# A two-layer transformer kernel: load layout, order of the first splits, waits at the FFN, and the last residual

## The edit

- The host lays out W_qkv, W_out and x in the order in which a partition reads them, so that each load is one contiguous run per partition; each piece has its own staging buffer.
- In the first q product the terms with the low part of the weights come before those with the low part of x. ScalarE and VectorE split the first weight piece before x of group 0, and 5 instead of 8 filler matmuls follow the first transposes.
- The FFN engines no longer wait for `setup`. TensorE waits for the last split of a weight (`wait_read`) and of x (`xl_done`) instead.
- The last tile's residual is added on TensorE, as identity times x into the bank of the down product; VectorE's statistics and normalise read that bank.

```diff
...
 EPS = 1e-5
+QUARTERS = ((0, 0, 1), (0, 1, 2), (0, 2, 3), (0, 3, 4), (1, 0, 1), (1, 1, 2), (1, 2, 3), (1, 3, 4), (2, 0, 2), (2, 2, 4))
+def in_loads(w_qkv):
+    i = w_qkv.shape[1] // 3
+    chunks = w_qkv.reshape(DC, P, 3, i).transpose(2, 1, 0, 3)
+    return np.concatenate([chunks[of, :, :, first * i // 4:last * i // 4].ravel() for of, first, last in QUARTERS])
+def in_halves(w_out):
+    inner, d = w_out.shape
+    return np.ascontiguousarray(w_out.reshape(2, inner // P // 2, P, d).transpose(0, 2, 1, 3)).reshape(inner, d)
+def by_partition(x):
+    b, n, d = x.shape
+    return np.ascontiguousarray(x.reshape(b * n // GT, TILES, P, d).transpose(0, 2, 1, 3)).reshape(b, n, d)
 class At:
...
     for n, ((lh, _), (rh, _)) in enumerate(terms):
         nc.tensor.matmul(out, lh, rh, start=n == 0, stop=False)
+    stationary_low()
+    for (_, ll), (rh, _) in terms:
+        nc.tensor.matmul(out, ll, rh, start=False, stop=False)
     moving_low()
-    for (lh, _), (_, rl) in terms:
-        nc.tensor.matmul(out, lh, rl, start=False, stop=False)
-    stationary_low()
-    for n, ((_, ll), (rh, _)) in enumerate(terms):
-        ins = nc.tensor.matmul(out, ll, rh, start=False, stop=n == len(terms) - 1)
+    for n, ((lh, _), (_, rl)) in enumerate(terms):
+        ins = nc.tensor.matmul(out, lh, rl, start=False, stop=n == len(terms) - 1)
     return ins
...
     assert IC == PAIRS
     GROUPS_ALL = len(X)
     BLOCKS_ALL = GROUPS_ALL * BLOCKS
-    x_v = x.rearrange("(n t p) d -> n p t d", t=TILES, p=P)
+    x_v = x.rearrange("(n p t) d -> n p t d", t=TILES, p=P)
     with ExitStack() as ctx:
         def sb(name, shape, dt=FP32, at=ctx):
             return at.enter_context(nc.sbuf_tensor("a_" + name, shape, dt))
...
         with ExitStack() as early:
-            staged = [sb(f"staged{i}", [P, DC, INNER], at=early) for i in range(3)]
+            pieces = [(i, first * INNER // 4, last * INNER // 4) for i, first, last in QUARTERS]
+            staged = [sb(f"staged{k}", [P, DC, last - first], at=early) for k, (_, first, last) in enumerate(pieces)]
             staged_o = sb("staged_o", [P, IC, D], at=early)
         AO = [sb("att_h", [P, IC, P], FP32R), sb("att_l", [P, IC, P], FP32R)]
         E = [[sb(f"probs{b}{k}", [P, QUAD, 2 * W]) for k in range(2)] for b in range(2)]
...
-        PIECES = [(i, first * INNER // 4, last * INNER // 4)
-                  for i, first, last in ((0, 0, 1), (0, 1, 2), (0, 2, 3), (0, 3, 4), (1, 0, 1), (1, 1, 2), (1, 2, 3), (1, 3, 4), (2, 0, 2), (2, 2, 4))]
-        parts = [tuple(w[:, :, first:last] for w in (staged[i], Wq[i][0], Wq[i][1])) for i, first, last in PIECES]
+        parts = [(staged[k][:],) + tuple(w[:, :, first:last] for w in Wq[i]) for k, (i, first, last) in enumerate(pieces)]
         O_PARTS = len(parts)
         parts += [tuple(w[:, half * IC // 2:(half + 1) * IC // 2, :] for w in (staged_o, Wo[0], Wo[1])) for half in range(2)]
-        w_v = w_qkv.rearrange("(c p) n -> p c n", p=P)
-        o_v = w_out.rearrange("(c p) n -> p c n", p=P)
-        sources = [w_v[:, :, i * INNER + first:i * INNER + last] for i, first, last in PIECES]
-        sources += [o_v[:, half * IC // 2:(half + 1) * IC // 2, :] for half in range(2)]
+        ends = [D * sum(last - first for _, first, last in pieces[:k]) for k in range(len(pieces) + 1)]
+        sources = [w_qkv[a:b].rearrange("(p c n) -> p c n", p=P, c=DC) for a, b in zip(ends, ends[1:])]
+        o_v = w_out.rearrange("(a p c) n -> a p c n", a=2, p=P)
+        sources += [o_v[half] for half in range(2)]
         def pieces_used(kind, n):
             i = "qkv".index(kind)
             end = (n % 2 + 1) * INNER // 2 if kind == "v" else (n + 1) * INNER // 4
-            return next(k + 1 for k, (of, first, last) in enumerate(PIECES) if of == i and end <= last)
+            return next(k + 1 for k, (of, first, last) in enumerate(pieces) if of == i and end <= last)
         scoreB = [bank(f"score{k}") for k in range(2)]
         transB = [bank(f"trans{k}") for k in range(2)]
...
                 act.wait_ge(q_proj, 4 * GROUPS_ALL)
                 phases.highs(act)
+            high(0)
             fill(At(0), "x", 0)
-            high(0)
             high(1)
             high(2)
             fill(At(0), "q", 0)
...
                 dve.wait_ge(projected, at.after(2, t + 1))
                 nc.vector.tensor_tensor(X[at.n][:, t, :], outB, X[at.n][:, t, :], ALU.add).then_inc(added, 1)
+            low(0)
             fill(At(0), "x", 0)
-            low(0)
             low(1)
             low(2)
             low(3)
...
                                                        X[at.n][:, t, c * P:(c + 1) * P], ident[:])
                     last.then_inc(xT_done, 1)
                     if first:
-                        keep_busy(nc, spare, ident, 8)
+                        keep_busy(nc, spare, ident, 5)
                     return
                 if first and i == 1:
                     pe.wait_ge(xh_done, 1)
...
         hB = ctx.enter_context(nc.psum_tensor("d_hT", [P, 2, 512], FP32))
         outB = ctx.enter_context(nc.psum_tensor("d_down", [P, 512], FP32))
+        last_sum = xB[:, 0:D]
         hplus = sem("hplus")
         hscaled, hrounded = sem("hscaled"), sem("hrounded")
         added, stated, aggregated, varied = carried.added, carried.stated, carried.aggregated, carried.varied
...
                 ins.then_inc(hT_done, 1)
-            def down_chunks(at, chunks, lows):
+            def down_chunks(at, chunks, lows, out, first):
                 high, low = hT[at.b]
                 for c in chunks:
-                    nc.tensor.matmul(outB[:, 0:D], high[:, c, :], W2[0][:, c, :], start=(c == 0), stop=False)
+                    nc.tensor.matmul(out, high[:, c, :], W2[0][:, c, :], start=(first and c == 0), stop=False)
                 for c in chunks:
-                    nc.tensor.matmul(outB[:, 0:D], high[:, c, :], W2[1][:, c, :], start=False, stop=False)
+                    nc.tensor.matmul(out, high[:, c, :], W2[1][:, c, :], start=False, stop=False)
                 pe.wait_ge(hl_out, lows)
                 for c in chunks:
-                    ins = nc.tensor.matmul(outB[:, 0:D], low[:, c, :], W2[0][:, c, :], start=False, stop=(c == FC - 1))
+                    ins = nc.tensor.matmul(out, low[:, c, :], W2[0][:, c, :], start=False, stop=(c == FC - 1))
                 return ins
             def down(at):
                 pe.wait_ge(hT_out, at.after(1, 1))
                 wait_earlier(pe, added, at.since(1, 0, EARLIER))
-                down_chunks(at, range(FC), at.after(1, 1)).then_inc(multiplied, 1)
+                down_chunks(at, range(FC), at.after(1, 1), outB[:, 0:D], True).then_inc(multiplied, 1)
+            def last_input():
+                pe.wait_ge(xl_done, END.after(1, 1))
+                nc.tensor.matmul(last_sum, ident[:], X[LAST], start=True, stop=False)
             def gate_up_half(part, a):
                 inputs.gate_up(pe, END, part, [a])
...
             def down_half(a):
                 pe.wait_ge(hT_out, END.after(1, 1 + a))
-                pe.wait_ge(added, END.since(1, 0, EARLIER))
-                ins = down_chunks(END, HALF_CHUNKS[a], END.after(1, 1 + a))
+                ins = down_chunks(END, HALF_CHUNKS[a], END.after(1, 1 + a), last_sum, False)
                 if a == 1:
                     ins.then_inc(multiplied, 1)
-            pe.wait_ge(setup, 1)
+            w.wait_read(pe, w.JOBS - 1)
+            pe.wait_ge(xl_done, At(inputs.AHEAD - 1).after(1, 1))
             x_transposes(At(2))
             gate_up(At(1))
             x_transposes(At(3))
...
             down(At(4))
             h_transposes(At(6))
             down(At(5))
+            last_input()
             down(At(6))
             h_transposes_half(0)
             h_transposes_half(1)
...
                 act.wait_ge(hidden, END.after(1, 0))
                 nc.scalar.activation(gate[:, a, :], guB[:, a, 0:HALF], ACT.Silu).then_inc(gated, 1)
-            act.wait_ge(setup, 1)
             gates(At(0))
             inputs.steps(act, At(4))
             inputs.high(act, At(2), xB)
...
                 b = at.b
                 dve.wait_ge(rooted, at.since(1, 1, EARLIER))
                 dve.wait_ge(finished, at.after(1, 0))
-                nc.vector.tensor_scalar(X[at.n], X[at.n], mv[b][:, 0:1], rstd[b][:], ALU.subtract, ALU.mult).then_inc(finished, 1)
-            dve.wait_ge(setup, 1)
+                nc.vector.tensor_scalar(X[at.n], last_sum, mv[b][:, 0:1], rstd[b][:], ALU.subtract, ALU.mult).then_inc(finished, 1)
+            def last_statistics():
+                dve.wait_ge(multiplied, END.after(1, 1))
+                dve.wait_ge(aggregated, END.since(1, 0, EARLIER))
+                nc.vector.bn_stats(stats[:], last_sum).then_inc(stated, 1)
             inputs.largest(dve, At(6))
             inputs.scale(dve, At(6))
             h_up(At(0))
...
             statistics(At(6))
             aggregate(At(6))
```

(7 more changed lines are left out.)

## The computation

```python
x = L0_attn_x                                                    # (16, 512, 256) f32
x = _layernorm(x + _L0_attn_ref(x, w_qkv, w_out), axis=-1)       # 16 heads of 64, window 64
x = _layernorm(x + _L0_ffn_ref(x, theta, phi, theta_noise, phi_noise), axis=-1)
x = _layernorm(x + _L1_attn_ref(x, ...), axis=-1)
x = _layernorm(x + _L1_ffn_ref(x, w_gate, w_up, w_down), axis=-1)

def _L0_attn_ref(x, w_qkv, w_out):
    qkv = x @ w_qkv                                              # (256, 3072)
    q, k, v = jnp.split(qkv, 3, axis=-1)
    ...
    return out @ w_out                                           # (1024, 256)

def _L1_ffn_ref(x, w_gate, w_up, w_down):
    gate = fp4_linear(x, w_gate)                                 # both sides rounded to FP4, blocks of 16
    y = fp4_linear(x, w_up)
    h = jax.nn.silu(gate) * y
    return fp4_linear(h, w_down)
```

## Baseline

| what | before |
|---|---|
| time, median of 3 runs | 339.87 us (lowest 339.82) |
| profiled execution: time, span of the slowest core | 340.2 us, 338.4 us |
| spans of the 8 cores | 335.7 to 338.4 us |
| TensorE matmul (PE) busy | 320.1 us, 95% |
| VectorE (DVE) busy | 290.0 us, 86% |
| ScalarE (ACT), GpSimd (POOL) busy | 243.0 us (72%), 197.1 us (58%) |
| loads of W_q and W_k, 8 of 256 KB | 7.9 us from issue to landing |
| loads of x, 4 of 256 KB | 10.0 us from issue to landing |

### Profiler output for the unedited kernel

How to read it: one execution, slowest core, us unless ns; L and a number is a source line. 1 busy time by engine, 2 the same in 40 slices (tenths; PEclk the granted TensorE clock), 3 DMA queues, 4 the chain that set the end, 5 groups by cost and what they waited for, 6 DMA issues and landing times. The chain is left out here.

```text
span 338.4 us, 10255 instructions; the slowest of 8 cores (335.7 to 338.4 us)
## 1 busy us (share of the span) xinstructions
PE 320.1 (95%) x3957; PEld 286.6 (85%) x3957; DVE 290.0 (86%) x672; ACT 243.0 (72%) x793; POOL 197.1 (58%) x247
## 2 busy tenths in 40 slices
PE   7799999999999999999899899999999898999984
PEld 5788989899889988988786778878787788999983
DVE  1489998778899878987788997898999889999995
ACT  2655698586576688997568999999899955444443
POOL 5003431714515767593485597985899986756733
PEclk9799999999999999999999999999999999999999
DMA  6983217400032050300011010002002000000002
GB/s 155 305 275 73 68 19 240 95 2 3 2 64 65 13 176 17 79 2 4 0 25 41 2 40 11 4 2 65 2 4 49 3 0 2 1 2 0 17 31 78
DMA packets 13438, 17.22 MB, mean 51 GB/s; under 512 B 1616, under 2 KB 11344, under 8 KB 13008
## 3 DMA queue, kind: packets, MB, share of 16 engines
q1 hardware_dynamic: 13392, 16.59, 18.7%
HBM read 10.03 MB, written 1.05 MB: 33 GB/s over the span
## 5 line engine op out<-in xcount | busy, mean ns | idle before, releaser
L406 POOL TENSOR_TENSOR a_probs<-a_probs,a_inv 128x512 f32<-128x512 f32 x32 | 35.2, 1106 | 77.3 <-DVE a_inv L691 77.1
L476 ACT ACTIVATE a_probs<-a_scores,a_negmax 128x128 f32<-128x128 f32 x128 | 49.9, 396 | 8.1 <-DVE a_negmax L687 7.9
L1920 ACT ACTIVATE c_probs<-c_scores,c_negmax 128x128 f32<-128x128 f32 x128 | 49.9, 397 | 0.7 <-DVE c_negmax L2118 0.7
L1772 POOL TENSOR_TENSOR c_probs<-c_probs,c_inv 128x512 f32<-128x512 f32 x32 | 33.0, 1046 | 11.6 <-DVE c_inv L2129 11.5
L502 ACT COPY a_probsT<-a_trans 128x512 f32<-128x512 f32 x32 | 18.2, 587 | 10.6 <-PE a_trans L1049 9.1
L1920 ACT ACTIVATION_READ_ACCUMULATOR c_probs<-c_scores,c_negmax 128x1 f32 x128 | 24.9, 194 | 0.0
L476 ACT ACTIVATION_READ_ACCUMULATOR a_probs<-a_scores,a_negmax 128x1 f32 x128 | 24.7, 193 | 0.0
L215 DVE TENSOR_TENSOR a_scores<-a_score,masks 128x512 f32<-128x512 f32 x32 | 21.6, 678 | 3.0 <-ACT a_probs L476 2.1
L221 DVE TENSOR_TENSOR c_scores<-c_score,masks 128x512 f32<-128x512 f32 x32 | 21.6, 676 | 0.9 <-PE c_score L2600 0.3
L2118 DVE TENSOR_REDUCE c_negmax<-c_scores 128x4 f32<-128x512 f32 x32 | 21.6, 677 | 0.2
L687 DVE TENSOR_REDUCE a_negmax<-a_scores 128x4 f32<-128x512 f32 x32 | 21.4, 677 | 0.3
(11 more groups left out here) (333 smaller groups left out, 1199.6 us busy)
## 6 DMA issues: line engine op xcount, KB each, us to landing
a_v_shifted<-a_v SPq DMA_DIRECT2D x6, 512.0 KB, 5.5
a_staged<-L_attn_w_qkv SPq DMA_DIRECT2D x8, 256.0 KB, 7.9
c_v_shifted<-c_v SPq DMA_DIRECT2D x12, 128.0 KB, 2.3
x<-L_attn_x SPq DMA_DIRECT2D x4, 256.0 KB, 10.0
a_staged<-L_attn_w_qkv SPq DMA_DIRECT2D x2, 512.0 KB, 9.4
a_staged_o<-L_attn_w_out SPq DMA_DIRECT2D x2, 512.0 KB, 10.4
out<-x SPq DMA_DIRECT2D x8, 128.0 KB, 1.7
d_rows<-L_ffn_w_down SPq DMA_DIRECT2D x1, 704.0 KB, 8.8
```

Of the source, the lines that this page charges most:

```text
L406: nc.gpsimd.tensor_tensor(e[:], e[:], inv[:, j % 2, k, :].unsqueeze(2).to_broadcast([P, QUAD, 2 * W]), ALU.mult).then_inc(normed, 1)
L476: last = nc.scalar.activation(E[j % 2][k][:, u, :], Sm[k][:, u, :], ACT.Exp, bias=negmax[:, k, u:u + 1], accum_out=sums[:, j % 2, k, u:u + 1])
L1772: nc.gpsimd.tensor_tensor(e[:], e[:], inv[:, j, k, :].unsqueeze(2).to_broadcast([P, QUAD, 2 * W]), ALU.mult).then_inc(normed, 1)
L1920: last = nc.scalar.activation(E[j][k][:, u, :], Sm[k][:, u, :], ACT.Exp, bias=negmax[:, k, u:u + 1], accum_out=sums[:, j, k, u:u + 1])
```

## On the chip

Change in run time: -0.31%.

The kernel takes 338.66 us (median of 8 runs, 338.57 to 339.04) against 339.72 us before (median of 8): a ratio of 0.9969, 95% interval [0.9959, 0.9979]. It is faster by 1.1 us, 0.3%, where 4.0 us had been forecast.

What follows compares the result with a forecast made beforehand. The prediction took TensorE, held by weight loads, to bound the start and VectorE the FFN. It summed 3.2 us (start), 0.5 us (seam) and 0.3 us (end) to 4.0 us, giving 335.9 us, range 333.7 to 338.6 us.

Steps and rivals of the forecast that it cites:

- The start: Start of the kernel, TensorE bound by weight loads: idle 1.9, clock 0.8 and earlier x 0.5 us, together 3.2 us.
- The idle of 1.9 us before the second product of q: Start: TensorE's 1.90 us idle while ScalarE waits for the second piece of W_q; all 1.9 us counted as gain.
- The clock, 1.5 us of slow steps: Start, after the idle: 17 matmuls step by 0.210 us, losing about 1.5 us; half, 0.8 us, counted as gain.
- The earlier x: Start: longer load runs should bring the inputs forward; an estimated 0.5 us for x.
- the rival that the prediction named for the slower side: Start: x waits about 0.6 us, 12 more matmuls cost 0.09 us extra each: 341.6 us; slower by over 2%: 0.02.
- The seam: Seam to the FFN: VectorE waits 0.90 us for GpSimd's memset; an estimated 0.5 us comes back.
- The end: Kernel end: the 0.42 us residual leaves the chain, the last normalise meets ScalarE's of tile 6; 0.3 us comes back.
- That the gain of the start reaches the end: Whole kernel: TensorE is busy for 95% of the span, so nearly all of the start's 3.2 us should reach the end.

## Looking back

### Why the prediction was wrong

The change made the kernel faster by 1.1 us (ratio 0.9969 [0.9959, 0.9979]) and not by 4.0 us. The main cause is that the start gives about 1 us and not 3.2 us: TensorE's second product of q hangs on the second piece of W_q, and the new loads bring that piece only 0.7 us earlier. With the new loads alone the kernel before got to 0.9959 and 0.9964 of its time in two sets of runs, 1.2 to 1.4 us, and its median core (the median span of the 8 cores) came 0.55 and 0.93 us earlier. The prediction was in four steps.

**The start, forecast at 3.2 us: this step failed.** It was worked out from one core. Its three terms:

- *The idle of 1.9 us before the second product of q, taken whole.* 1.90 us is the longest of the eight cores; the median is 1.0 us. And it did not go: after the change the median idle is 0.7 us in one trace and 1.0 us in another. What came earlier is the first product (6.50 us before, 5.72 and 5.61 us after) and with it the second (9.54 us before, 8.65 and 8.86 us after): 0.7 to 0.9 us, where the terms for the idle and for x add up to 2.4 us. The second product needs the second weight piece, which ScalarE took up at 7.9 us before and at 7.2 us after. An earlier first product is of no use by itself: with 8 filler matmuls instead of 5 it starts 0.9 us later and the second starts no later. Part of the piece's delay is the traffic of pieces that nobody needs yet: with the third piece and all behind it held back until x had landed, it was taken up at 6.6 us. On a core of the whole change, 164 GB/s over the first 7.2 us are 1.18 MB, of which x and the two first pieces are 0.79 MB. What sets the rest of the delay stays open.
- *The clock, 1.5 us of slow steps, half of it counted.* The spell at clock 0.5 (1.2 GHz) belonged to core 2 of the trace of before; the other seven cores had none. In two sets of runs of before, a core at a mean clock of 0.995 or less, which is what core 2 had, was the slowest in 8 of 29 and 9 of 22 executions, and those took 340.5 and 340.0 us against 338.9 and 338.6 us. After the change it came up again (337.0 us on one core, the others 334.2 to 335.6 us). When TensorE was made to wait longer before the second product, median idle 1.9 us, three of eight cores fell into it. Where the idle was short the slowest core never had so low a clock: in 0 of 18 executions with the new loads alone (median idle 0.1 and 0.5 us) and in 0 of 10 of the change with 8 fillers (median idle 0), against 2 of 9 with the change as it is. So the spell follows an idle at the start, on some cores, and the change did not end that idle, because it brought the first product forward about as much as the second.
- *The earlier x, 0.5 us.* The split of x began at 5.10 us before and at 5.06 us after: nothing. The new order puts it behind the first weight piece on ScalarE. With the old loads it moved to 5.98 us, and the kernel was slower by 0.26% [0.07, 0.45]. This was the rival that the prediction named for the slower side, a delay of x by 0.6 us and then twelve matmuls at the low clock. Both are real: the delay was 0.9 us, and on four of eight cores, against one before, the whole first product ran at 1.2 GHz. The second product, which waits for its weight piece, started no later for it (9.46 against 9.54 us), and the last normalise of attention 0 came 0.4 us later. With the faster loads the delay is gone.

**The seam, forecast at 0.5 us: right.** Without the wait for GpSimd's memset, the stretch from the last normalise of attention 0 to the first low part of the FFN went from 133.56 to 133.12 us, 0.4 us. Not all of the 0.90 us came back, as the prediction said: VectorE now waits 0.72 us for ScalarE's steps at the next rounding.

**The end, forecast at 0.3 us: a miss.** From the last quantised half to the end the kernel took 8.52 us before and 8.51 us after. The residual of 0.42 us is gone, but the prediction put the next limit one step too late. It named ScalarE's normalise of tile 6; the wait that came up is the one before it: the last aggregate overwrites the mean and variance of tile 5 and waited 0.47 us for ScalarE's normalise of that tile. And a normalise that reads PSUM takes 0.54 us instead of 0.41 us.

**That the gain of the start reaches the end.** It did: with the loads alone the 0.9 us at the second product of q were 1.0 us at the last normalise of attention 0 (159.31 to 158.30 us), and the span was as much shorter, 336.21 to 335.33 us in the medians of the profiled executions.

**The trace after shows no gain, and that is not the change's doing.** In it every core has the clock at 0.81 for 11 to 15 us from about 15 us on, the stretch to the last normalise of attention 0 is 0.4 us longer than in the trace of before, and the typical core ends where it did (336.2 us in both). It looks as if a denser start had called the lower clock. It had not: the same kernel on another chip has none, with its median core at 335.05 us, and on the chip of the last runs the unchanged kernel before has the same mean clock of 0.991 on its median core and is 0.9 us longer than elsewhere. The spell costs about 1 us (336.05 against 335.05 us for the kernel after, with 1.1 us of it in the stretch to the last normalise of attention 0, 159.74 against 158.65 us; 337.23 against 336.3 us for the kernel before), and takes it from both. Whether the 8 executions of before that stand beside the first measurement had it was not recorded, so its ratio of 0.9969 cannot be corrected for it; the ratio of 0.9957 [0.9936, 0.9978] on the chip without it agrees within the intervals.

### What to carry to other kernels

Before a wait or a clock of the trace is priced, look whether the other cores have it: the slowest core of one execution is the slowest for a reason of its own, and its rows overstate what a change gives. Where two steps in a row each wait for a load, speeding up what leads to the first only lengthens the wait before the second; here it is the second weight piece that counts. A load that several products wait for in turn is sped up by its layout only as far as the pieces queued behind it let it; count the bytes moved until it lands against the bytes needed. Where one step is taken out of a chain, list every wait of each step that remains, buffers that are overwritten among them, and take the latest.

### What the runs showed that was not expected

- A third level of the granted clock, 0.8125. It stands in the trace of the kernel after and in both traces from the chip of the last set of runs, once in an execution and near its start: 15.1 us on all four cores of one die, equal within 0.01 us in each trace, and 7.9 to 10.7 us on the cores of the other. There the lengths go in pairs of cores: 7.87, 7.87, 8.07 and 8.07 us on cores 4 to 7 of one trace, 7.87, 7.87, 8.47 and 8.47 us in the next. TensorE stayed full throughout and the clock came back by itself. The profiled executions on the chips of the first two sets never had it, the kernel after among them. That it goes with the chip, or with its state at that time, is read from this; what decides it was not tried.
- With 8 filler matmuls after the first transposes instead of 5, the change gave the narrowest spread of all kernels of the experiments (337.36 to 337.89 us in 10 executions, against 337.29 to 338.90 us in 9 with 5): its slowest core never spanned over 336.1 us, while with 5 fillers one spanned 336.5 us or more in 4 of 9. The medians, 337.73 and 337.91 us, are apart by less than either spread. Its idle before the second product of q was 0 on the median core, not 1.0 us. Whether it is this, or the longer warm-up, that keeps the clock from falling to 0.5 was not tested.
